# Experts on picks: unit rows loaded five units ahead, zeros written inside the stage, and a reordered projection list

**Profiler page.** The page is one execution under the profiler, slowest core; times in us unless marked ns, Lnnn a source line. Parts: engine busy times, 40 slices in busy tenths (PEclk is TensorE's granted clock), DMA queues, the critical chain, the costliest instruction groups (busy, mean ns, idle before and its releaser), DMA issues. The chain is left out here.

```text
span 1061.6 us, 17596 instructions
## 1 busy us (share of the span) xinstructions
PE 690.8 (65%) x6277; PEld 426.8 (40%) x6277; DVE 504.9 (48%) x1427; ACT 410.7 (39%) x619; POOL 490.5 (46%) x680
## 2 busy tenths in 40 slices
PE   7758888885704556566565784658999971389530
PEld 3325454553602233333233452325676640256320
DVE  6867687884522212122232566453445478622115
ACT  5436666675102222122222272436667624023112
POOL 7936566665477700004700055005656633178852
PEclk9959899998556766666666697788999985589875
DMA  5754654420012311112311166349999916035435
GB/s 180 236 154 130 164 163 143 141 90 32 6 52 91 109 59 40 60 51 76 111 41 59 49 199 179 98 159 187 206 187 185 146 46 163 6 72 111 84 29 156
DMA packets 152468, 118.13 MB, mean 111 GB/s; under 512 B 14912, under 2 KB 135360, under 8 KB 152256
## 3 DMA queue, kind: packets, MB, share of 16 engines
q1 hardware_dynamic: 141504, 103.32, 38.2%
q0 software_dynamic: 9728, 12.73, 5.8%
q10 hardware_dynamic: 1152, 0.98, 0.3%
HBM read 67.17 MB, written 49.41 MB: 110 GB/s over the span
## 5 line engine op out<-in xcount | busy, mean ns | idle before, releaser
L958 POOL DMA_INDIRECT m_got<-downs,m_idx x64 | 61.0, 954 | 225.2 <-DMA downs<-m_ob 206.3
L722 DVE TENSOR_SCALAR m_gatec<-m_ps_g,m_wbuf 128x512 f32<-128x512 f32 x30 | 22.5, 750 | 224.8 <-PE m_ps_g L549 224.7
L538 PE MATMUL m_ps_x<-ident,m_xin 128*128 128x128 f32 x120 | 31.7, 418 | 144.9 <-DMA m_xin<-picked 144.9
L2211 ACT ACTIVATE a_prob<-a_ps_pair 128x1024 f32<-128x1024 f32 x96 | 93.1, 1024 | 48.3 <-PE a_ps_pair L2047 36.1
L1881 ACT ACTIVATE a_prob<-a_ps_pair 128x1024 f32<-128x1024 f32 x96 | 96.4, 1024 | 28.2 <-PE a_ps_pair L1684 25.6
L1922 POOL TENSOR_SCALAR_AFFINE_SELECT a_prob<-a_prob 128x512 f32<-128x512 f32 (+1 forms) x96 | 75.7, 790 | 58.4 <-ACT a_prob L1881 57.9
L2223 POOL TENSOR_SCALAR_AFFINE_SELECT a_prob<-a_prob 128x512 f32<-128x512 f32 (+1 forms) x96 | 76.7, 807 | 50.7 <-ACT a_prob L2211 50.6
L1820 DVE TENSOR_REDUCE a_mx<-a_ps_pair 128x4 f32<-128x1024 f32 x64 | 77.8, 1221 | 38.0 <-PE a_ps_pair L1725 37.6
L538 PEld LDWEIGHTS m_ps_x<-ident,m_xin 128*128 128x128 f32 x120 | 21.0, 211 | 151.7 <-DMA m_xin<-picked 150.2
L868 ACT ACTIVATE m_xT<-m_ps_x 128x512 f32<-128x512 f32 x30 | 17.9, 597 | 158.0 <-PE m_ps_x L538 157.9
L950 POOL DMA_INDIRECT picked<-xn,m_idx x64 | 62.7, 980 | 33.1 <-issue 19.2
(11 more groups left out here) (314 smaller groups left out, 1646.7 us busy)
## 6 DMA issues: line engine op xcount, KB each, us to landing
qst<-scratch_q SPq DMA_DIRECT2D x64, 128.0 KB, 3.6
kst<-scratch_k SPq DMA_DIRECT2D x64, 128.0 KB, 3.9
picked<-a_empty SPq DMA_DIRECT2D x30, 256.0 KB, 2.6
m_xin<-picked SPq DMA_DIRECT2D x30, 256.0 KB, 2.9
downs<-m_ob SPq DMA_DIRECT2D x30, 256.0 KB, 2.0
scratch_q<-m_parts SPq DMA_DIRECT2D x16, 384.0 KB, 2.6
scratch_k<-m_parts SPq DMA_DIRECT2D x16, 384.0 KB, 3.2
qst<-scratch_q SPq DMA_DIRECT2D x32, 192.0 KB, 4.2
```

The source lines that it names most:

```text
L538: last = nc.tensor.transpose(ps_x[n % 2][:, j * P:(j + 1) * P], xin[:, n % XIN, j * P:(j + 1) * P], ident[:, :])
L958: nc.gpsimd.indirect_dma_start(out=got[:, c % GBUFS, k, t * P:(t + 1) * P], out_offset=None, in_=done_d[c // 4], in_offset=bass.IndirectOf ...
L2211: nc.scalar.activation(prob[:, r % 6, :], pair[r % 2][:, :], ACT.Square, scale=scale, bias=1.0).then_inc(s_e, 1)
```

**Starting point.**

| what | value |
|---|---|
| median of 3 runs | 1059.83 us (1059.21 to 1064.76) |
| the profiled execution's own time | 1063.29 us |
| its span in the profile | 1061.6 us |
| TensorE busy in the span | 690.8 us (65%) |
| VectorE, ScalarE, GpSimd busy | 504.9, 410.7, 490.5 us |
| softmax attention of layer 0 | about 61 to 261 us |
| head of experts on picks | 261 to 330 us |
| loop | 330 to 614 us |
| projection | 614 to 718 us |

**Task.**

```python
x = L0_attn_x                                              # (16, 256, 128)
x = layernorm(x + softmax_attention(x, Wqkv, Wo, bo))      # 16 heads, rotary, causal
x = layernorm(x + experts_on_picks(x))                     # the stage of the change
x = layernorm(x + taylor_attention(x, Wq, Wk, Wv, Wo))     # its q, k and v projections end that stage
x = layernorm(x + experts_on_tokens(x))

def experts_on_picks(x):                                   # 8 experts, each token picks 2
    top_vals, top_idx = top_k(x @ router_weight, 2)
    w = softmax(top_vals)
    gate, up = split(x @ gate_up_proj[e] + gate_up_proj_bias[e])
    act = (clip(up, -7, 7) + 1) * min(gate, 7) * sigmoid(1.702 * min(gate, 7))
    return sum(w[e] * (act @ down_proj[e] + down_proj_bias[e]) for e in the two picks)
```

**Change tried.** XIN becomes 6, so `load(n)` stands ahead of `store(n - 5)`. The zeros leave softmax attention: GpSimd clears a tile `empty` at the head of experts on picks, SP writes it 30 times ahead of the first load, and each `scatter` waits for the 15 copies of its half. `prefix(0)` moves from behind the last `logits` to behind `logits(4)`. In the projection `turn_next(c + 1)` stands ahead of the last `less_mid`, `keep_v` moves from VectorE to the end of ScalarE's chunk, and ScalarE normalises chunk c + 1 (not c + 2) behind `mid(c, 2)`.

```diff
-XIN, WBUFS, OBUFS, GBUFS = 4, 3, 3, 4
+XIN, WBUFS, OBUFS, GBUFS = 6, 3, 3, 4
+FRONT_PREFIX = 5
...
+                def clear(n):
+                    sp.dma_start(unit_rows(picked, n), empty[:, :]).then_inc(s_clear[n // NUNIT], 16)
...
+                sp.wait_ge(s_empty, 1)
+                for n in range(NU2):
+                    clear(n)
                 for n in range(NU2 + XIN - 1):
                     if n < NU2:
                         load(n)
...
                     logits(c - 1)
+                    if c == FRONT_PREFIX:
+                        prefix(0)
                 logits(NCH - 1)
-                prefix(0)
                 prefix(1)
...
+                nc.gpsimd.memset(empty[:, :], 0.0).then_inc(s_empty, 1)
+
                 def scatter(h):
+                    pool.wait_ge(s_clear[h], 16 * NUNIT)
                     pool.wait_ge(s_idx, h + 1)
...
-                    if 1 <= u <= 2 * NUNIT:
-                        if u == 1:
-                            sp.wait_ge(s_empty, 1)
-                        rows_of = picked[(u - 1) // NUNIT][UNIT * ((u - 1) % NUNIT):UNIT * ((u - 1) % NUNIT) + UNIT, :]
-                        sp.dma_start(rows_of.rearrange("(p j) c -> p (j c)", j=4), empty[:, :]).then_inc(s_clear, 16)
```

More of the change, by code:

```diff
@@ L391, in picked_experts @@
         gatec, upc, glu, act = [sb(n, [P, 2, CH]) for n in ("gatec", "upc", "glu", "act")]
+        empty = sb("empty", [P, CH])
         ob = sb("ob", [P, OBUFS, CH])
@@ L422, in picked_experts @@
         s_min = sem("minus_identity_ready")
+        s_empty = sem("zeros_ready")
+        s_clear = [sem(f"picked_rows_cleared{i}") for i in range(2)]
         s_sc = [sem(f"picks_scattered{i}") for i in range(2)]
@@ L633, in _ @@
                     less_hi(c, 2)
-                    if c + 1 < NCH:
-                        turn_next(c + 1)
                     less_mid(c, 1)
@@ L639, in _ @@
                     less_mid(c, 2)
+                    if c + 1 < NCH:
+                        turn_next(c + 1)
                     less_mid(c, 3)
@@ L774, in lo @@
                     nc.vector.tensor_copy(part(c, i, 2), ps_qk[i][:, :]).then_inc(s_lo, 1)
[L776 to L780, removed]
                 for c in range(2):
@@ L827, in _ @@
                         lo(c, i)
-                    keep_v(c)
                     if 4 <= c + 2 < NCH:
@@ L898, in mid, with keep_v @@
                     nc.scalar.activation(part(c, i, 1), ps_qk[i][:, :], ACT.Copy).then_inc(s_mid, 1)
+                def keep_v(c):
+                    act_e.wait_ge(s_vp, c + 1)
+                    act_e.wait_ge(s_ones, 1)
+                    nc.scalar.activation(v_all[:, 4 * c:4 * c + 4, :, 0:HD],
+                                         ps_v[:, :].rearrange("p (t h d) -> p t h d", t=4, h=H), ACT.Copy).then_inc(s_vc, 1)
                 for c in range(4):
@@ L930, in _ @@
                     mid(c, 1)
[L931 to L934, removed]
                     hi(c, 3)
                     mid(c, 2)
+                    if c + 1 < NCH:
+                        if c + 1 >= 2:
+                            normalise_next(c + 1)
+                        copy_next(c + 1)
                     mid(c, 3)
-                    if 4 <= c + 2 < NCH:
-                        normalise_next(c + 2)
+                    keep_v(c)
             @block.gpsimd
             def _(pool):
+                nc.gpsimd.memset(empty[:, :], 0.0).then_inc(s_empty, 1)
                 def scatter(h):
+                    pool.wait_ge(s_clear[h], 16 * NUNIT)
                     pool.wait_ge(s_idx, h + 1)
@@ L1550, in attend_softmax @@
     scale = HD ** -0.5
-    ident, ident_bf, tri4, picked = consts["ident"], consts["ident_bf"], consts["tri4"], consts["picked"]
+    ident, ident_bf, tri4 = consts["ident"], consts["ident_bf"], consts["tri4"]
     qst, kst = stacks
@@ L1658, in _ @@
                 sp.wait_ge(s_later, 16 * len(later))
-                sp.wait_ge(s_clear, 32 * NUNIT)
             @block.tensor
@@ L1955, in _ @@
                 take_v(0)
-                nc.gpsimd.memset(empty[:, :], 0.0).then_inc(s_empty, 1)
                 for u in range(-LEAD, NU):
```

3 lines of the change are left out of this document (removed).

**Estimate beforehand.** Bounds named: loads behind stores in the loop, the projection's wait for normalisation, SP's full list in attention. Gains 170.4 + 29.3 + 11 + 4.4 (head) = 215.1 from 1063.3 give 848.2; less 2, forecast 846, range 832 to 890.

**Outcome.** The edit saved 20.7% of the run time.

The changed kernel takes **842.18 us** (median of 8 runs, 838.01 to 844.95), beside 1062.28 us for the kernel before (8 runs, 1059.08 to 1064.76) on the same chip. The ratio is **0.7929, with a 95% interval of 0.7910 to 0.7948**: 20.7% less time. The forecast was 846, with a range of 832 to 890.

A forecast was written before the change was run, and what follows sets the result against it.

The forecast's parts named there:

- The ring: Unit loop before: load, transposes, products, copy, store and next load follow one another in 10.2 us, despite four buffers.
- the two periods of lead: Unit loop: six buffers issue each load two periods before its transposes, 6.84 us against 4.0 to 5.4 needed.
- the full clock: Unit loop: TensorE was expected at granted clock 1.00, 3.42 us a unit, rather than 6.38 at mostly half clock.
- VectorE's backlog: Unit loop, units 27 to 29: VectorE has more work than the shorter period holds; 5 us allowed.
- 10.3 + 27 x 3.42 + 5.8 + 5: Loop's forecast length: first load to transposes, 27 units, last unit and way out, late VectorE work; 113.4 us, gain 170.4.
- The ring was put at 9.8: Projection chunks 3 to 6: VectorE's 6.6 us tail, transposes, copies and subtractions, 9.8 us instead of 17.5; gain 29.3.
- TensorE's wait there bounds the gain at 12.4: Softmax attention: removing 22 zero copies at 0.50 us from SP's list gains 11 us, at most TensorE's wait for small copies.
- the cover: Head: zero copies had 9 us to spare before delaying the scatter; the head's gain was put at 4.4 us.
- Half clock in the loop: Rival: units take 6.38 us because of small gaps and narrow instructions; whole 921 us, chance 0.07.
- Loads that are still late: Rival in the unit loop: slow landings leave the lookahead undelivered, period 4.04 us; whole 863 us, chance 0.10.
- Half clock in the projection: Rival: TensorE's 6.66 us a chunk doubles to 13.3; 42 us more, whole 888 us, chance 0.07.
- The low end of the range, 832: Whole kernel: the range's lower limit, from projection chunks of 9 us and 5 us less of VectorE's backlog.

The follow-up runs named there:

- the combined run: Changed kernel with VectorE's list lightened at the loop's end, second root behind chunk 0's copies, and the projection's tail cut in two: 831.45 us, ratio 0.7856.
- taking the tail out of the ring: Changed kernel with VectorE's projection tail (adding picks, statistics, root, normalising) one chunk further ahead in its list: 838.40 us, ratio 0.7908.
- the second profile: Profile from a repeat of the unaltered changed kernel beside the other runs: median 841.12 us, ratio 0.7940; the profiled execution took 846.0 us.

**Why the prediction was right, and where it was off.**

**Loop: right in its mechanism, 4.2 us too small.** The ring, the two periods of lead, the full clock and VectorE's backlog all showed. Of the sum 10.3 + 27 x 3.42 + 5.8 + 5, the unit was mis-sized: 3.42 was read, from first to last product, off the one unit of before that ran without a wait. In a row of units the next transposes start 0.16 us before the last down product ends (366.01 against 365.12 + 1.05), so a unit takes 3.26, 27 x 0.16 = 4.3 us less. The backlog was 5: without it 9.9 + 27 x 3.26 + 5.8 = 103.7, and 104.1 is what the combined run shows; the changed kernel has 109.2 to 111.5. Loads landed in 3.0 us at the median. The longest, 5.3, is among the first six, issued together; from 320 us on it is 4.2, within the 4.3 I had allowed.

**Projection: right.** The ring was put at 9.8 and came at 9.9 to 10.05; the chunks without a tail went from 7.63 to 8.06, 0.43 against 0.5. Three runs move it as it says: the old order gives all of it back, VectorE's 0.7 us show about one for one, and taking the tail out of the ring uncovers the next bound. The V copy hides on ScalarE, as said. That the gain of 29.2 meets the forecast to 0.1 is luck: with the second profile's 79.1 us it is 25.5.

**Attention: the step that failed.** I took 22 copies at 0.50, 11.0 us, and held that "TensorE's wait there bounds the gain at 12.4". The timeline of TensorE after has the 24th and the 27th unit's value products at

```profile
198.53 1.07 PE L1744 MATMUL a_ps_x<-a_prob,a_v_now 128*32 128x256 f32 x16
...
213.65 1.07 PE L1744 MATMUL a_ps_x<-a_prob,a_v_now 128*32 128x256 f32 x16
```

and before they start at 212.41 and 229.26. So 13.9 us were gained by the end of the very stretch in which I counted, 0.63 a copy, and 1.7 more by the next copies, which I had put at nothing; from there on the lead stays at 15.6. The stretches up to the 24th unit, before and after, show what the wait left out:

```profile
84.50:212.41 127.91, 109.34 (x2084) 64.29 (x2084) 100.03 (x166) 84.74 (x122) 82.21 (x188) 0.96 0.53 152
84.50:198.53 114.03, 107.07 (x2085) 63.03 (x2081) 98.66 (x163) 85.03 (x122) 82.02 (x188) 1.00 0.45 122
```

TensorE stands 18.6 us before and 7.0 after. Of these 11.6 us the wait for the small copies gave 10.6 (12.4 to 1.8), close to my 11, and other waits 1.0. The remaining 2.3 us are busy time, 109.3 against 107.1, at a granted clock of 0.96 before and 1.00 after. With the copies put back TensorE stands 18.7 us up to the same unit, and the clock is 0.99: the idle time comes back whole, the busy time hardly (107.3). So the wait of one engine for one cause was no bound. From the fifth unit to the 24th the clock is 0.94 to 0.98 in the four profiles that have the copies in the list, and 1.00 in the ten that don't; whether TensorE's longer waits are what lowers it is not shown.

The Trainium skill, DMA: Bandwidth & Descriptors, "Issuing engines are not separate DMA queues", says that the time a sequencer takes to start a DMA is usually small relative to the DMA itself. The trace agrees: SP issues a zero copy in 0.50 us at the median, and it lands 2.6 us after. But SP's list had no idle time to take these 0.50 us from, and thirty copies of 2 KB cost 12.3 us there, thirty of 256 KB 14.3, so the term is not near zero.

**Head: right.** 3.9 and, alone, 4.5 us against 4.4. SP took 18.1 us for the 30 copies where I had 15, with the DMA engines busy all of that time at 385 GB/s, and the cover was long enough.

**The rivals.** Half clock in the loop did not come: TensorE was busy 40.00 of 40 us, without the gaps on which that rival rested. Loads that are still late did not come either; the five-buffer run shows that they would have been next. Half clock in the projection, which I gave 0.07 as a whole, came in pieces: chunks 4 and 6 at 0.83, each behind a chunk in which TensorE had waited 1.7 to 1.8 us for the tail. I had read one chunk of before, chunk 2 at 1.00, and missed that its chunks 3 to 6, each with a wait of 7.4 to 7.6 us in it, ran at 0.72 to 0.80. Chunk 4 of before:

```profile
655.32:672.79 17.47, 9.08 (x29) 4.33 (x28) 9.25 (x37) 5.69 (x11) 1.68 (x2) 0.80 0.43 133
```

In the first profile of the changed kernel VectorE's ring hides the slower products, and chunk 4 takes as long as chunk 3. In the second, chunk 4 runs at 0.74 and takes 10.86 us, and the last chunk, without a tail, 2.7 us more than in the first. The Trainium skill, TensorE: Matmul & The Clock Gate, "A second HAM failure mode: psum-queue depth-cycling", describes a clock that swings because TensorE idles briefly between groups of matmuls; the trace agrees that the clock swings behind short waits (1.00 in chunk 3, 0.83 in chunk 4, 1.00 in chunk 5), and the waits are here for VectorE.

The total fell within 4 us of the forecast, against a gain of 220 us. That closeness is partly luck: loop and attention were some 4 us low each, the profiled execution of the changed kernel lay 3.9 below its median, and I had taken 2 off. The low end of the range, 832, lies 6 us below what its two terms give: chunks of 9 us and 5 us less backlog come to 846 - 3.2 - 5 = 838.

**What to carry to other kernels.**

A buffer count helps only by the place in the issuing list that it gives a load: write down which store a load stands behind, count the periods from that store to the use, and compare with copy, issue and landing; the count at which it fits is a step, and one below still costs 22 us on 109. In a list that had no idle time, thirty small DMAs cost nearly what thirty large ones did, and the wait of one engine for that list didn't bound what came free. And an edit that takes one ring away is worth what the next one allows: here a tail, then the gathers' pace, then a list order that puts ready copies behind a wait for those gathers.

**What the chip showed that I had not expected.**

With five buffers TensorE stood 12 of 80 us in pieces of up to 1.5 us and kept the granted clock at 1.00; in the projection, stretches at 0.83 came behind waits of 1.7 to 1.8 us, and behind one of 3.40. Which of these idle pieces costs the clock the runs don't settle. The changed kernel's own times spread from 838 to 846 us, and its two profiles, 7.7 us apart, show where slower products take part in that: the loop was 2.3 us longer, with two of its last three down products at half clock (2.07 us each) where the first profile has one (1.92), and the projection 3.7, of which the last chunk was 2.7. The other 1.7 us lie elsewhere.
